# Attribute blocks of the cell rounds: loaded by ACT's DMA queue instead of SP's

## What was changed

The load of 127 partitions of an attribute block in the cell rounds is issued by ACT, one group after ACT has packed the block that stood in the same buffer. SP keeps the load of the last partition in the first rounds, and else raises the semaphore of that load by hand, with a wait for the pack ahead of it. The loads ahead of the cell rounds stay on SP.

```diff
--- before.py
+++ after.py
@@ -475,6 +475,8 @@
         def tile(t):
             return slice(t * P, (t + 1) * P)
 
+        at_v = attr[0:EFULL, :].rearrange("(p c) f -> p (c f)", c=EC)
+
 
         def chunk(n):
             return n // BLOCKS, slice(n % BLOCKS * CHUNK, (n % BLOCKS + 1) * CHUNK)
@@ -600,18 +602,18 @@
                          fill.unsqueeze(1).broadcast_to([P, NSLOT // P // FILL, FILL * RF])).then_inc(s_fill, 16)
 
 
-            at_v = attr[0:EFULL, :].rearrange("(p c) f -> p (c f)", c=EC)
             at_last = attr[EFULL:EDGES, :].rearrange("(p c) f -> p (c f)", p=1)
 
-            def load_attr(q, j, last):
-                if not (isinstance(q, int) and q == 0):
+            def load_last(q, j):
+                cols = ds((q * NSC + j) * (CB * FE), CB * FE)
+                sp.dma_start(attr_in[EP - 1:EP, j, :], at_last[:, cols]).then_inc(s_last[j], 16)
+
+            def load_attr(q, j):
+                if q:
                     sp.wait_ge(s_pack, q * NSC + (j + 1 - NSC))
                 cols = ds((q * NSC + j) * (CB * FE), CB * FE)
                 sp.dma_start(attr_in[0:EP - 1, j, :], at_v[:, cols]).then_inc(s_at[j], 16)
-                if last:
-                    sp.dma_start(attr_in[EP - 1:EP, j, :], at_last[:, cols]).then_inc(s_last[j], 16)
-                else:
-                    sp.sem_inc(s_last[j], 16)
+                load_last(q, j)
 
             def store_chunk(n):
                 a, cols = chunk(n)
@@ -624,7 +626,7 @@
             expo_bytes = big[:, 0:EXPO_RING * S].bitcast(mybir.dt.uint8).rearrange("p (n s) -> p n s", n=EXPO_RING)
             expo_blocks = expo_all.rearrange("(d s p c) -> d p s c", s=NT, p=P, c=P)
             for j in range(NSC):
-                load_attr(0, j, True)
+                load_attr(0, j)
             r = 0
             for turn in range(len(CHUNKS_BESIDE)):
                 for n in chunks_beside(turn):
@@ -632,11 +634,11 @@
                     if turn == 0 and n == FIRST_PACK:
                         r += 1
                         for j in range(NSC):
-                            load_attr(r, j, True)
+                            load_attr(r, j)
                 if turn == 0 or (turn % 2 == 1 and r < EARLY - 1):
                     r += 1
                     for j in range(NSC):
-                        load_attr(r, j, True)
+                        load_attr(r, j)
             assert r == EARLY - 1
             for i in range(STAGE):
                 sp.wait_ge(s_stored[i], 16 * len(range(i, CHUNKS, STAGE)))
@@ -658,7 +660,13 @@
                 for c in range(groups):
                     load_expo(Group(r * CELL_ROUND + c, c, 0), c, at_blocks[c * G:(c + 1) * G])
                     if attr and c in (1, 3, 5):
-                        load_attr(r + EARLY - 1, c // 2, last)
+                        q, j = r + EARLY - 1, c // 2
+                        sp.wait_ge(s_pack, q * NSC + (j + 1 - NSC))
+                        sp.nop(nofuse=True)
+                        if last:
+                            load_last(q, j)
+                        else:
+                            sp.sem_inc(s_last[j], 16)
             cell_round(0, False, False)
             with sp.Fori(1, LAST_ROUNDS - EARLY + 1) as q:
                 cell_round(q, True, True)
@@ -1104,9 +1112,17 @@
                     sources(at(2))
             act.wait_ge(s_code, 1)
 
+            def load_attr(q, j):
+                act.wait_ge(s_pack, q * NSC + (j + 1 - NSC))
+                act.nop(nofuse=True)
+                act.dma_start(attr_in[0:EP - 1, j, :], at_v[:, ds((q * NSC + j) * (CB * FE), CB * FE)])\
+                    .then_inc(s_at[j], 16)
+
             def beside(r, c):
                 if c in (1, 3, 5) and not (isinstance(r, int) and (r == 0 or r > CELL_ROUNDS)):
                     pack(r + EARLY - 1, c // 2)
+                if c in (2, 4, 6) and not (isinstance(r, int) and r >= CELL_ROUNDS):
+                    load_attr(r + EARLY, c // 2 - 1)
             cell_sweep(act, cell_step, beside, CELL_ROUNDS)
 
             def copy_pair(dst_, width, b, on_pe, copied, base=0):
```

## The program it belongs to

```python
# layer 0: softmax over the edges of a destination, then a weighted sum of source rows
norm = jnp.sqrt(jnp.sum(H * H, axis=1, keepdims=True))
Hn = H / jnp.maximum(norm, EPS)
scores = jnp.sum(Hn[row] * Hn[col], axis=1)
m = jax.ops.segment_max(scores, row, num_segments=num_nodes)
e = jnp.exp(scores - m[row])
s = jax.ops.segment_sum(e, row, num_segments=num_nodes)
out = jax.ops.segment_sum((e / s[row])[:, None] * H[col], row, num_segments=num_nodes)
...
# layer 1 reads edge_features[edge] beside the two nodes of each edge
x = jnp.concatenate([node_features[src], node_features[dst], edge_features], axis=-1)
...
# layers 2 and 3: a relational and a transformer convolution on the same edges
```

## Baseline

| | before |
|---|---|
| time, median of 3 runs | 6363.93 us (6355.58 to 6376.16) |
| the profiled execution | 6364.37 us |
| its span | 6362.6 us |
| busy: PE, VectorE, ACT, POOL | 4380.0, 4187.6, 2589.9, 4159.4 us |
| line 649, issues of exponential loads by SP | 1512, from 602.9 to 1698.9 us |
| line 610, issues of attribute loads by SP | 162, of which 126 in the cell rounds |
| SPq L649 in the chain that ended last | 10% of the span |

### One profiled run, no edit

How to read it: one execution, slowest core, us unless ns; L and a number is a source line. 1 busy time by engine, 2 the same in 40 slices (tenths; PEclk the granted TensorE clock), 3 DMA queues, 4 the chain that set the end, 5 groups by cost and what they waited for, 6 DMA issues and landing times.

```text
span 6362.6 us, 153185 instructions
## 1 busy us (share of the span) xinstructions
PE 4380.0 (69%) x34809; PEld 3747.4 (59%) x34828; DVE 4187.6 (66%) x13075; ACT 2589.9 (41%) x8398; POOL 4159.4 (65%) x4299
## 2 busy tenths in 40 slices
PE   2444777777866666664333333888888879888887
PEld 2223677777755556563333333777777767777776
DVE  7998566666666666653434444777777757777776
ACT  1222666666533333333111111444444434444443
POOL 0543666666277777755777776777777747777774
PEclk7676555555555555555555555555555555555555
DMA  3343444444322222222111112111111121111113
GB/s 124 116 117 87 106 111 111 112 112 111 87 41 40 40 41 41 41 25 61 26 26 26 26 26 27 25 26 26 26 26 26 26 22 26 26 26 26 26 26 22
DMA packets 595918, 328.88 MB, mean 52 GB/s; under 512 B 222328, under 2 KB 529585, under 8 KB 595820
## 3 DMA queue, kind: packets, MB, share of 16 engines
q0 software_dynamic: 137024, 129.39, 11.9%
q1 hardware_dynamic: 458796, 198.31, 11.8%
HBM read 245.12 MB, written 82.18 MB: 51 GB/s over the span
## 4 chain that ended last, share of the span: by engine, by line
POOL 25%; issue 23%; PE 16%; SPq 13%; DVE 12%; DMA 9%; ACT 1%; DVEq 1%; POOLq 0%; ACTq 0%
POOL xg L573 25%; SPq L649 10%; DMA xg<-conv_nodes,gidx 6%; PE PS L785 5%; PE PS L776 2%; DVE qT_all L1516 2%; DVE qT_all L1517 2%; PE PS L999 1%; SPq L654 1%; PE PS L766 1%; PE PS L808 1%; PE PS L794 1%; DMA xg<-relation_nodes,gidx 1%; DMA big<-edges_by_source 1%; DVE big L1481 1%
## 5 line engine op out<-in xcount | busy, mean ns | idle before, releaser
L573 POOL DMA_INDIRECT xg<-conv_nodes,gidx x1808 | 1709.4, 945 | 650.9 <-issue 465.0
L550 POOL DMA_INDIRECT edges_by_destination<-row,slot_i x810 | 846.6, 1045 | 774.9 <-ACT slot_i L1065 548.3
L573 POOL DMA_INDIRECT xg<-relation_nodes,gidx x832 | 785.3, 944 | 349.9 <-issue 246.8
L573 POOL DMA_INDIRECT xg<-source_part,gidx x832 | 810.6, 974 | 292.3 <-issue 251.7
L896 PE MATMUL PS<-qT_all,xg 128*128 x3024 | 734.3, 424 | 248.8 <-DVE xg L1731 247.0
L785 PE MATMUL PS<-xg,sort_b 128*128 128x66 f32 x3616 | 879.6, 425 | 3.6 <-DVE sort_b L1903 3.6
L1821 DVE TENSOR_TENSOR OUT<-OUT,PS 128x65 f32 (+1 forms) x1664 | 369.7, 222 | 770.7 <-PE PS L999 549.0
L896 PEld LDWEIGHTS PS<-qT_all,xg 128*128 128x128 f32 x3024 | 683.6, 331 | 291.1 <-issue 290.3
L999 PE MATMUL PS<-xg,sort_b 128*128 128x64 f32 x1664 | 408.6, 427 | 642.3 <-DMA xg<-relation_nodes,gidx 368.4
L785 PEld LDWEIGHTS PS<-xg,sort_b 128*128 128x128 f32 x3616 | 812.8, 330 | 43.7 <-issue 30.1
L999 PEld LDWEIGHTS PS<-xg,sort_b 128*128 128x128 f32 x1664 | 370.5, 328 | 681.0 <-issue 640.4
(11 more groups left out here) (348 smaller groups left out, 8803.6 us busy)
## 6 DMA issues: line engine op xcount, KB each, us to landing
big<-edges_by_source SPq DMA_DIRECT2D x1512, 64.0 KB, 2.1
edges_by_source<-sort_a SPq DMA_DIRECT2D x125, 320.0 KB, 2.9
xg<-conv_nodes,gidx POOLq DMA_INDIRECT x1808
edges_by_destination<-feat SPq DMA_DIRECT2D x1, 15688.0 KB, 44.6
rows<-edges_by_destination SPq DMA_DIRECT2D x208, 74.0 KB
xg<-source_part,gidx POOLq DMA_INDIRECT x832
xg<-relation_nodes,gidx POOLq DMA_INDIRECT x832
edges_by_destination<-row,slot_i POOLq DMA_INDIRECT x810
```

Source lines behind the costliest of these rows:

```text
L550: pool.indirect_dma_start(out=t_edge1[:, :], in_=row1[:, j, c * RF:(c + 1) * RF], in_offset=None, out_offset=bass.IndirectOffsetOnAxis(ap= ...
L573: pool.indirect_dma_start(out=xg[:, g.ring, j, cols], out_offset=None, in_=table[:, :], in_offset=bass.IndirectOffsetOnAxis(ap=gidx[:, g.r ...
```

## Measured

New time over old: 0.9761, so faster.

| | before | after |
|---|---|---|
| time, median | 6359.77 us (6355.58 to 6376.16) | 6210.46 us (6199.59 to 6222.27) |
| ratio | | 0.9761, 95% interval 0.9733 to 0.9789 |
| profiled execution, its span | 6364.37, 6362.6 us | 6203.27, 6201.5 us |
| exponential loads, first and last start | 602.9, 1698.9 us | 603.0, 1537.1 us |
| SPq in the chain that ended last | 13% | 3% |

The whole difference lies in the cell sum: the last exponential load starts 161.8 us earlier, and the span of the profiled execution is 161.1 us shorter. That execution is one of the faster ones of the changed kernel; between the medians it is 149 us. TensorE's granted clock in the cell sum is 0.50 of full speed, its level of 1.2 GHz, before (860 to 1612 us) and after (860 to 1470 us), so the clock has no part in the difference.

A forecast was written before the change was run, and what follows sets the result against it. SP was taken to bound the cell sum: its 23.07 us round would fall to 20.3 us, 2.8 us in each of 42 rounds, about 117 us, cut to 113 us for five rounds: 6251 us, between 6200 and 6325.

The forecast's parts named there:

- SP's queue bounds the cell sum: In the cell sum the path runs along SP: a round takes 23.07 us, 18.9 us where no attribute loads are left.
- An attribute load costs its issue, its address and wait instructions and a hold, three times per round about 4.2 us: SP, cell sum: issue 0.25 us, 0.6 us to the next load's start, exponential load behind held 1.42 us.
- If the hold came from the transfer itself and not from SP's queue: Cell sum, alternative: block loads still held, only about 1 us per round goes, 6320 us; no separate chance given.
- ACT may be held at its issue, and the kernel be slower: Cell sum: ACT held at its issue, its round some 26 us, kernel about 6490 us; slower had chance 0.05.
- A round falls to 20.3 us, with POOL close by as the next floor: Cell sum: SP's round about 19.7 us, taken as 20.3 us; POOL needs 1.28 us per scatter, 19.2 us per round.
- 2.8 us saved in each of 42 rounds, 113 us in all: Cell sum: 2.8 us per round, about 117 us; five rounds keep last-partition loads on SP, so 113 us.

## Review

### Why the prediction was right, and where its size missed

The forecast was 6251 us, between 6200 and 6325; the kernel took 6210.46 us.

The main cause: in the cell rounds SP's queue set the pace, and each attribute load of 127 partitions held the issue of the exponential load behind it, which took 1.37 us on average over 111 such places, where most others take 0.33 to 0.38 us. Taking the load off SP's queue took the hold with it, and the kernel fell from 6359.77 to 6210.46 us. With the loads left on SP and only cut to 112 partitions, which are there in 2.1 us instead of about 6 us, the issue behind took 0.34 to 0.35 us and the kernel 6242.66 us: the shape of the load, by way of the hold, is most of the 149 us, and the issues themselves are the smaller part.

The Trainium skill, page "DMA: Bandwidth & Descriptors", section "Why a DMA increments its semaphore by 16 and not by 1", says that such a transfer runs on the largest number of DMA engines up to 16 that divides its partitions: one for 127, sixteen for 112 and for 128. The landing times of about 6, 2.1 and 2.1 us agree with it, and so do the packets: at the median the 127 rows of a load pass in 4.1 us, 112 rows in 0.6 us. Which DMA engines moved the rows was not read from a trace here, and why a long transfer holds the next issue is not shown either.

Point by point:

- *SP's queue bounds the cell sum.* Right. Of the chain that ended last, 65% lay on SP's exponential loads from 1100 to 1340 us before; after, no line of SP stands in that stretch of it. From 860 to 1470 us SP waited for nothing before, and 37.8 us for ACT's packs after.
- *An attribute load costs its issue, its address and wait instructions and a hold, three times per round about 4.2 us.* The parts are right, the sum is not: the figures named, 0.62 us up to the next load's start and 1.42 - 0.35 us of hold, make 5.1 us for three. The 4.2 us are the round of 23.07 us less one of 18.9 us without attribute loads, and the forecast was built on these rounds.
- *If the hold came from the transfer itself and not from SP's queue, the block loads would still be held, and the time be 6320 us.* This did not happen, and the alternative was put too sharply: the hold needs both, a transfer of this shape and SP's next issue behind it. On ACT's queue the 127 rows still take 5.5 us to pass at the median, yet SP's block loads take 0.38 us; and without these loads at all the kernel took 6202.37 us, 8 us less, within the spread.
- *ACT may be held at its issue, and the kernel be slower.* It was not: its 126 issues took 0.22 us at the median and 0.53 us at most.
- *A round falls to 20.3 us, with POOL close by as the next floor.* The round was 20.22 us over 36 rounds, but that it came out so close is partly luck. The 20.3 us were a margin of 0.6 us put on 19.7 us for SP; where POOL was relieved of a fifth of its scatters, SP turned a round in 18.7 us. The limit was POOL, whose floor had been put at 19.2 us with 1.28 us per scatter: after the change a scatter took 1.33 us, which makes 19.9 us, and waits of 0.4 us came on top. With one scatter in five left out, the changed kernel took 6161.15 us. Why a scatter takes longer was not isolated; the traffic alone does not set it: from 860 to 1400 us a scatter took 1057 ns in the changed kernel at 130 GB/s, and 1022 ns with one in five left out at 138 GB/s.
- *2.8 us saved in each of 42 rounds, 113 us in all.* This is the step that was too small, in three terms. The one round that was read took 23.07 us, while the 36 rounds took 23.63 us on average: 0.56 us per round missing, some 20 us. The five first rounds, in which SP also loads the last partition, were put down for a little less gain; they were the dearest, 25.1 us each before, and gained 22.7 us together (about 4.5 us each). In them the small load stood behind the large one and took the hold, 1.25 us at the median of 15; after the change it takes 0.25 to 0.29 us. And the stretch behind the last attribute load was left out: it gained 12.3 us, 67.4 us instead of 79.7 us. SP, no longer the limit, had run ahead into its ring of eight slots: when ACT packed the last block of attributes, 116 block loads were still to be issued after the change, and 136 before. At 0.59 us each (before, the last 144 loads took 85.03 us) the 20 loads are 11.8 us.
- A rival that was not in the prediction, that the loads now come early enough for ACT, was tried as well: with the loads on SP but most of a round earlier, ACT's waits for attributes vanished (230.6 us in 752 us before), and the kernel still took 6324.21 us; the 37 us that this won are the shorter holds, 1.1 us a round.

The Trainium skill, page "DMA: Bandwidth & Descriptors", section "Issuing engines are not separate DMA queues", says that issuing from several engines saves only the sequencer's time of issue, usually small beside the transfer itself. Here the measured saving goes further: the issue and its instructions were 0.6 us per load, and the hold on the issue behind it, 1.0 us on average, was larger than that.

### What to carry to other kernels

When the queue of one engine sets the pace, price a transfer by how long the next issue behind it takes, not by its own issue; a partition count such as 127 can make that the larger part, and 112 instead took most of it away. Average the round over the whole stage, first rounds and tail included, before multiplying: one round read from the middle gave 113 us where 149 us were won. Then look for the next floor in the engine with the shortest gaps, here POOL, and measure that floor in the changed kernel: 1.28 us per scatter became 1.33 us.

### What was not expected of the hardware

- A load of 127 partitions x 640 B was waited for until about 6 us after its issue; one of 112 partitions was there in 2.1 us, as long as a 64 KB block load of 128 partitions takes.
- The hold is paid by the next DMA issue in the same queue, 0.80 to 2.45 us in 111 places where 0.33 to 0.38 us are usual, and not if the queue has 2.0 us of other work (a load of addresses) first: the issue behind that took 0.34 to 0.35 us in 37 places.
